# Output matmuls as pairs of 64-row tiles, scores in the middle of a step, and extra work at other steps

## What was changed

Each output matmul of 128 rows becomes two of 64 rows, one on the upper and one on the lower half of the array, which write different PSUM banks. A step has two turns, between which the banks change places, and the scores of a later step stand between the turns. The conv of a row pair stands in two halves, ahead of step 0's outputs and between the turns of step 5; row sums stand between the turns of step 7, tap products and channel products ahead of step 9. The drain waits for a whole step. The extra work of VectorE and ScalarE is moved to other steps, and the split of the taps is spread over four steps. The last four steps of the kernel, which have no scores to make, keep the 128-row matmuls.

```diff
-DRAIN_AT = 3
-NORMALISE_AT = 2
-STATS_AT, DEV_AT = 5, 16
-X_HIGH_AT, X_LOW_AT = (3, 5), (5, 7)
-ROWS_HIGH_AT = (7, 9, 11, 16)
+DRAIN_AT = 2
+NORMALISE_AT, NORMALISE_LAST_AT = 2, 9
+STATS = {0: 1, 1: 1, 2: 3, 3: 1, 4: 1, 5: 1, 6: 1, 7: 1, 8: 1, 9: 3, 10: 2}
+CHAN_AT, DEV_AT, EPS_AT, ROOT_AT = 11, 16, 1, 2
+X_HIGH_AT, X_LOW_AT = 3, 9
+ROWS_HIGH_AT = (6, 9, 9, 15)
-M12_AT, HIDDEN_D_AT, HIDDEN_C_AT, TAP_BIAS_AT = 10, 12, 13, 14
-SPLIT_TAPS_AT = 14
-CONV_AT = (0, 5)
-ROW_SUMS_AT, CHANNEL_AT, TAP_PRODUCTS_AT = 8, 9, 10
-MEAN_AT, VAR_AT = 12, 14
+M12_AT, HIDDEN_D_AT, TAP_BIAS_AT, HIDDEN_C_AT = 9, 11, 12, 12
+SPLIT_TAPS_AT = 12
+CONV_AT = 5
+ROW_SUMS_AT, TAP_PRODUCTS_AT, CHANNEL_AT = 7, 9, 9
+MEAN_AT, VAR_AT = 12, 16
...
-            def drain(p, b):
+            def drain(p, b, last=False):
...
-                    if m == 0:
-                        dve.wait_ge(summed, 2 * p + b + 1)
+                    if last and m == 0:
+                        dve.wait_ge(summed, 1)
                     else:
                         dve.wait_ge(used, TAPS * (2 * p + b + 1) + USED0)
...
+            def outputs(g, l, n, turn):
+                k, rows = l % TAPS, output_rows(l)
+                if turn == 0:
+                    pe.wait_ge(lo_done, g + 1 + LO0)
+                else:
+                    pe.wait_ge(turned, g + 1)
+                for h in range(H):
+                    for j, (w, v) in enumerate(((wh, uh), (wh, ul), (wl, uh))):
+                        for half in range(2):
+                            m = (k + turn + half) % 2
+                            part = slice(M * half, M * half + M)
+                            first = k == 0 and turn == 0 and h == 0 and j == 0
+                            if first:
+                                pe.wait_ge(drained, 2 * (n - 1) + m + 1 + DR0)
+                            ins = nc.tensor.matmul(
+                                acc[:, m, :].rearrange("p (r c) -> p r c", c=COLS)[:, rows],
+                                w[part, h, ORDER[k], m * P:(m + 1) * P], v[part, l % 4, rows, h, :],
+                                start=first, stop=False, skip_group_check=True)
+                ins.then_inc(used if turn == 1 else turned, 1)
...
-                        if not (last and l + LEAD >= IMG):
-                            scores(g + LEAD, la, p + (1 if e + LEAD >= STEPS else 0))
                         if not final:
                             if e == 0:
                                 pe.wait_ge(dsb_done, p + 1)
-                            if e in CONV_AT:
-                                count = len(slots) // len(CONV_AT)
-                                conv_slots(p + 1, (q + 1) % PAIRS, CONV_AT.index(e) * count, count,
-                                           i + 1 if q == 2 and not last else None)
-                            if e == ROW_SUMS_AT:
-                                row_sums(p + 1)
+                                conv_slots(p + 1, (q + 1) % PAIRS, 0, len(slots) // 2)
+                            if e == TAP_PRODUCTS_AT:
+                                tap_products(p + 1)
                             if e == CHANNEL_AT:
                                 channel_slots(p + 1, 0)
                                 channel_slots(p + 1, 1)
-                            if e == TAP_PRODUCTS_AT:
-                                tap_products(p + 1)
...
-                        outputs(g, l, 2 * p + e // TAPS)
+                        if last and l + LEAD >= IMG:
+                            outputs_last(g, l)
+                            continue
+                        outputs(g, l, n, 0)
+                        scores(g + LEAD, la, p + (1 if e + LEAD >= STEPS else 0))
+                        if not final:
+                            if e == CONV_AT:
+                                conv_slots(p + 1, (q + 1) % PAIRS, len(slots) // 2, len(slots) // 2,
+                                           i + 1 if q == 2 and not last else None)
+                            if e == ROW_SUMS_AT:
+                                row_sums(p + 1)
+                        outputs(g, l, n, 1)
```

More of the change, by code:

```diff
@@ L225, in build @@
         lo_done = sem("lo_done")
+        turned = sem("turned")
         used = sem("used")
@@ L463, in step @@
                 if not (last and q >= PAIRS - 2):
[L464 to L475, removed]
+                    for c in range(WIN):
+                        if e == ROWS_HIGH_AT[c]:
+                            rows_high(p + 2, (q + 2) % PAIRS, c)
+                if not (last and q == PAIRS - 1):
+                    if e == X_HIGH_AT:
+                        x_high(p + 1, (q + 1) % PAIRS, 0)
+                        x_high(p + 1, (q + 1) % PAIRS, 1)
+                    if e == M12_AT:
+                        keep_m12(p + 1)
+                    if e == HIDDEN_D_AT:
+                        hidden_d(p + 1)
+                    if e == TAP_BIAS_AT:
+                        tap_bias(p + 1)
+                    if e == HIDDEN_C_AT:
+                        hidden_c(p + 1)
             for l in range(ROLL):
@@ L615, in x_low, with split_taps @@
                                         ALU.subtract).then_inc(xcl_done, 1)
[L617 to L635, removed]
+            def split_taps(p, q, part):
+                if part == 0:
+                    dve.wait_ge(dsb_done, p + 1)
+                    nc.vector.tensor_copy(dhi[:, 0], dsb[:]).then_inc(dstep, 1)
+                if part == 1:
+                    dve.wait_ge(dstep, 3 * p + 1)
+                    nc.vector.scalar_tensor_tensor(out=dsb[:], in0=dhi[:, 0], scalar=vec[:, 6:7], in1=dsb[:],
+                                                   op0=ALU.mult, op1=ALU.add).then_inc(dstep, 1)
+                if part == 2:
+                    dve.wait_ge(dstep, 3 * p + 2)
+                    nc.vector.tensor_copy(dhi[:, 1], dsb[:]).then_inc(dstep, 1)
+                if part == 3:
+                    dve.wait_ge(dstep, 3 * p + 3)
+                    nc.vector.scalar_tensor_tensor(out=dpart[:, q % 2], in0=dhi[:, 1], scalar=vec[:, 7:8], in1=dsb[:],
+                                                   op0=ALU.mult, op1=ALU.add).then_inc(dpart_done, 1)
             def gate(g, l):
@@ L706, in _ @@
             weights_low(2)
-            split_taps(0, 0)
-            split_taps_2(0, 0)
+            for part in range(4):
+                split_taps(0, 0, part)
             def step(i, l, last):
@@ L715, in step @@
                     dve.wait_ge(xn_done, p + 1)
-                if q == 1 and e == STATS_AT + CHUNKS // 2 and not last:
+                if q == 1 and e == CHAN_AT and not last:
                     dve.wait_ge(bn_done, i + 2)
@@ L721, in step @@
                     low(g - 1, (l - 1) % IMG)
+                if not last:
+                    if q == 1 and e == CHAN_AT:
+                        chan_stats(i + 1)
+                    if q == 1 and e == DEV_AT:
+                        group_dev(i + 1)
+                    if q == 2 and e == EPS_AT:
+                        group_eps(i + 1)
+                    if q == 2 and e == ROOT_AT:
+                        group_root(i + 1)
                 if e == DRAIN_AT and not (isinstance(p, int) and p == 0):
@@ L725, in step @@
                     drain(p, 0)
[L726 to L749, removed]
+                if q == 0 and e == NORMALISE_AT:
+                    normalise(i, p + 2, 2)
+                if q >= 2 and e == NORMALISE_AT and not last:
+                    normalise(i + 1, p + 2, q - 2)
+                if e == X_LOW_AT and not (last and q == PAIRS - 1):
+                    x_low(p + 1, (q + 1) % PAIRS, 0)
+                    x_low(p + 1, (q + 1) % PAIRS, 1)
+                if q == 0 and e == NORMALISE_LAST_AT:
+                    normalise(i, p + 3, 3)
+                if SPLIT_TAPS_AT <= e < SPLIT_TAPS_AT + 4 and not (last and q == PAIRS - 1):
+                    split_taps(p + 1, q + 1, e - SPLIT_TAPS_AT)
+                if q == 1 and e in STATS and not last:
+                    done = sum(n for c, n in STATS.items() if c < e)
+                    for c in range(done, done + STATS[e]):
+                        stats(i + 1, c)
             for l in range(ROLL):
@@ L760, in _ @@
             low(B * IMG - 1, IMG - 1)
-            drain(PAIRS * B - 1, 1)
+            drain(PAIRS * B - 1, 1, last=True)
         @block.tensor
@@ L786, in scores, with output_rows, outputs_last @@
                                      skip_group_check=True).then_inc(s_done, 1)
-            def outputs(g, l, n):
+            def output_rows(l):
                 q, e = divmod(l, STEPS)
                 b, k = divmod(e, TAPS)
-                tap = ORDER[k]
-                rows = slice(1 if q == 0 and b == 0 and tap // 3 == 0 else 0,
-                             BR - 1 if q == PAIRS - 1 and b == 1 and tap // 3 == 2 else BR)
+                dy = ORDER[k] // 3
+                return slice(1 if q == 0 and b == 0 and dy == 0 else 0,
```

(11 more changed lines are left out.)

## The computation

```python
x = x + conv(_gn(x))            # _gn: 32 groups, eps 1e-5

yc = relu(einsum('bnhw,mn->bmhw', x, w_c1) + b_c1)
c = einsum('bmhw,nm->bnhw', yc, w_c2) + b_c2
yd = relu(_conv3x3(x, w_d1, b_d1))
d = einsum('bmhw,km->bkhw', yd, w_d2) + b_d2
patches = _extract_patches(x)                      # the nine 3x3 shifts
attn = 1.0 + tanh(d[:, None, :, :, :] + c[:, :, None, :, :])
out = einsum('bnkhw,onk->bohw', patches * attn, W)
```

## Where the time went without the edit

| | before |
|---|---|
| time of the profiled execution | 2256.84 us |
| its span | 2254.8 us |
| TensorE matmul busy | 2172.6 us (96%) |
| VectorE busy | 1806.5 us (80%) |
| ScalarE busy | 1583.8 us (70%) |
| GpSimd busy | 700.6 us (31%) |
| mean granted TensorE clock | 0.992 |
| chain that ended last, TensorE's share | 94% |
| ... of it output matmuls | 66% |
| ... of it score matmuls of both kinds | 11% |

### Its profile

The page is one execution under the profiler, slowest core; times in us unless marked ns, Lnnn a source line. Parts: engine busy times, 40 slices in busy tenths (PEclk is TensorE's granted clock), DMA queues, the critical chain, the costliest instruction groups (busy, mean ns, idle before and its releaser), DMA issues.

```text
span 2254.8 us, 34241 instructions
## 1 busy us (share of the span) xinstructions
PE 2172.6 (96%) x11168; PEld 880.8 (39%) x11168; DVE 1806.5 (80%) x1822; ACT 1583.8 (70%) x2117; POOL 700.6 (31%) x513
## 2 busy tenths in 40 slices
PE   2599999999999999999999999999999999999998
PEld 1244444343444444444344444444444443444333
DVE  7679777897778977788877987789777897777776
ACT  1577777777776777776777767777777777776765
POOL 1533333333333333333333333233333233333100
PEclk9699999999999999999999999999999999999999
DMA  3012111201113101131101311102111201111101
GB/s 143 19 37 76 38 38 39 95 19 38 38 39 113 38 2 37 39 112 38 38 5 36 113 38 38 39 25 89 38 38 39 94 20 38 38 38 38 38 10 47
DMA packets 27755, 107.03 MB, mean 47 GB/s; under 512 B 1824, under 2 KB 2464, under 8 KB 27296
## 3 DMA queue, kind: packets, MB, share of 16 engines
q1 hardware_dynamic: 27264, 104.47, 12.7%
q10 hardware_dynamic: 288, 0.07, 0.0%
HBM read 70.98 MB, written 33.55 MB: 46 GB/s over the span
## 4 chain that ended last, share of the span: by engine, by line
PE 94%; DVE 2%; issue 2%; POOL 1%; ACT 1%; DVEq 0%; ACTq 0%; POOLq 0%
PE acc L805 66%; PE yp L826 11%; PE sc L785 8%; PE sc L781 3%; PE yp L845 2%; PE yp L854 2%; PE yp L836 1%; ACT t L397 0%; DVE bnst L557 0%; DVE u L646 0%; POOL xt L291 0%; POOL xn L313 0%; DVE ul L654 0%; DVE wpart L510 0%; DVE xt L291 0%
## 5 line engine op out<-in xcount | busy, mean ns | idle before, releaser
L397 ACT ACTIVATE t<-sc,vec 128x512 f32<-128x512 f32 x1152 | 713.1, 658 | 598.7 <-PE sc L785 497.1
L646 DVE SCALAR_TENSOR_TENSOR u<-t,xn 128x1024 f32<-128x1024 f32 x576 | 701.9, 1219 | 406.6 <-ACT t L397 404.4
L805 PE MATMUL acc<-uh,wh 128*128 128x512 f16 (+1 forms) x2304 | 873.2, 379 | 3.1 <-DVE osb L666 3.1
L805 PE MATMUL acc<-ul,wh 128*128 128x512 f16 (+1 forms) x2304 | 868.1, 377 | 0.0
L805 PE MATMUL acc<-uh,wl 128*128 128x512 f16 (+1 forms) x2304 | 868.1, 377 | 0.0
L654 DVE TENSOR_TENSOR ul<-u,uh 128x1024 f16<-128x1024 f32 x576 | 710.0, 1233 | 0.1
L291 POOL TENSOR_TENSOR xt<-xn 128x528 f32<-128x528 f32 x248 | 383.4, 1547 | 791.8 <-DVE ul L654 527.0
L404 ACT ACTIVATE uh<-u 128x1024 f16<-128x1024 f32 x576 | 609.1, 1058 | 0.5 <-PE acc L805 0.5
L296 POOL TENSOR_TENSOR xtl<-xt,xth 128x528 f16<-128x528 f32 x248 | 302.0, 1218 | 568.8 <-DVE ul L654 563.4
L805 PEld LDWEIGHTS acc<-uh,wh 128*128 128x128 f16 x2304 | 225.4, 98 | 358.4 <-issue 122.7
L805 PEld LDWEIGHTS acc<-uh,wl 128*128 128x128 f16 x2304 | 225.4, 98 | 267.0
(11 more groups left out here) (73 smaller groups left out, 825.5 us busy)
## 6 DMA issues: line engine op xcount, KB each, us to landing
xraw<-in_x_dram SPq DMA_DIRECT2D x32, 1024.0 KB, 8.9
osb<-in_x_dram SPq DMA_DIRECT2D x32, 1024.0 KB, 5.2
out_dram<-osb SPq DMA_DIRECT2D x32, 1024.0 KB, 4.0
wstage<-in_w_out_dram SPq DMA_DIRECT2D x1, 1280.0 KB, 13.9
osb<-in_w_out_dram SPq DMA_DIRECT2D x1, 1024.0 KB, 15.3
uh<-in_w_d_dram SPq DMA_DIRECT2D x1, 576.0 KB, 3.7
dsel<-in_delta_dram SPq DMA_DIRECT2D x1, 576.0 KB, 11.9
gavg<-in_group_avg_dram ACTq DMA_DIRECT2D x1, 64.0 KB, 3.5
```

The costliest lines, as they stand in the source:

```text
L397: nc.scalar.activation(t[:, :, h, :], sc[:, h, :].rearrange("p (r c) -> p r c", c=COLS), ACT.Tanh, bias=vec[:, 2 + h:3 + h]).then_inc(t_do ...
L646: nc.vector.scalar_tensor_tensor(out=u[:, l % 2].rearrange("p (r c) -> p r c", c=COLS), in0=t[:].rearrange("p r h c -> p (r h) c"), scalar ...
L805: ins = nc.tensor.matmul(into, w[:, h, tap, cols], v[:, l % 4, rows, h, :], start=(k == 0 and h == 0 and j == 0), stop=(k == TAPS - 1 and ...
```

## Timing with the edit

Run time went down by 2.5%.

The changed kernel takes 2200.01 us (median of four runs, 2193.39 to 2201.97) against 2255.84 us: a ratio of 0.9748, 95% interval 0.9726 to 0.977, 56 us less. The profiled execution took 2198.33 us, its span is 2196.2 us.

The account below looks back on a forecast made before the run. The prediction took TensorE to bound the kernel and summed 2256 - 108 + 18 = 2166 us, 8 in 10 between 2130 and 2225 us; faster 0.88, within 0.2% 0.03, slower 0.09.

Parts of the forecast that it names:

- this mechanism: Plain steps: scores and outputs of one tile shape save 0.21 us per step, 121 us over 576 steps, taken as 108 us.
- a slower pace of paired tiles: Output pairs: conv pairs take 0.229 us against 0.216; a small part may come with pairs as such, 10 us back.
- the cycle of two tanh (ScalarE) and a gate (VectorE): Steps with extra VectorE work: the 2.54 us cycle is closer to a 2.81 us step; 8 us back, drains included.
- the drains: Both output halves now wait for them before a new sum; part of the 8 us given back with the cycle.
- the list of what gives time back: Two things: paired tiles' pace, 10 us, and the tanh and gate cycle with drains, 8 us; 18 us in the sum.
- The strongest way to the other side: Output pairs all at 0.229 us (93 us back), VectorE-ScalarE cycle stalls TensorE 40 us: about 2281 us; slower given 0.09.

## Looking back

### Why the prediction was right in direction and range, and what it missed

**The main cause.** The kernel became 56 us faster (2255.84 to 2200.01 us) since the score matmuls no longer change TensorE's tile shape in every step. A plain step fell from 3.02 to 2.84 us; with the output matmuls alone put back to 128 rows, in the new order, it is 3.02 us again, and the kernel takes 2286.67 us instead of 2200.01. The forecast of 2166 us had this mechanism. It took 108 us for it; the row pairs (18 steps with their conv) inside an image shrank by 3.0 us on average, and 32 of them make 96 us.

**The terms that give back in every step.** The forecast put 10 us on a slower pace of paired tiles, and 8 us on the cycle of two tanh (ScalarE) and a gate (VectorE) and on the drains. The pace is about right in size and wrong in place: distances inside a turn stay at 0.216 us, and it is the first ones behind the scores that take 0.23 us, 0.02 to 0.03 us in a step. That is already in the 96 us, so gain and pace together were forecast as 98 us and came as 96. The drains cost nothing new: waits for them ahead of outputs are 2.4 us in the whole kernel, after 3.1 us before. VectorE itself waits longer ahead of them, 51.1 us in all instead of 6.3, but TensorE does not wait for it. Inside an image the cycle kept up: past the first steps of the kernel TensorE waits for a tanh only at the borders.

**The step that failed is the list of what gives time back.** It looked at plain steps and row pairs, and left out the borders between images, where the loops over the images turn (each engine's program jumps back to the start of its loop). The six row pairs over a turn should have shrunk by 3.0 us each and grew by 21.7 us in all instead, so 40 us came back there: 96 - 40 = 56. The border without a turn shrank by 3.0 us. With TensorE's and ScalarE's loops written out, the kernel took 2165.18 us, 35 us less than the change.

**How the loss arises.** Each engine stops where its loop turns: ScalarE 4.3 to 4.5 us and then 1.5 to 1.7 us (seen with TensorE's loop written out), TensorE 2.5 to 3.0 us, VectorE 2.5 to 2.9 us (seen with the loops of both others written out). In the changed kernel the six row pairs over a turn exceed the border without one by 44.7 us in all. TensorE stands idle in 33.9 us of them; most of the rest, about 9 us by an estimate from the granted clock (0.93 over 26 us at five of the six turns), is half clock behind these waits. Before, the scores of step 4 stood ahead of the conv of step 0, ScalarE did their tanh while TensorE was at the conv, and its turn, one step behind, lay under the rest of the conv and the outputs of step 0. The change put these scores behind the conv; ScalarE's turn comes after it, when TensorE needs its next tanh. TensorE's own stop became visible as well (0.31 to 0.76 us before), in part because the second half of a step now waits for the first, so less work is queued when its program comes to the turn: with the last step of an image as before, this stop fell from 2.5-3.0 us to 1.2-1.6 us. Why it did not fall to its old size is open. But the stops overlap, and ScalarE's ends last: with TensorE's loop alone written out, 2196.2 us, almost nothing was won, and with ScalarE's written out too, 2165.18 us, most of the loss was gone. Turning ScalarE's and VectorE's loops one step earlier, ahead of the tanh that waits for the conv anyway, gave 2177.38 us. The Trainium skill (Runtime: NRT & Kernel Launch, section Instruction fetch mechanics) says that a taken branch to code outside the fetched window has to fetch its target before execution goes on. The stops go with the loop and move with its turn, which agrees; that it is the fetch for which an engine waits there, no run here shows by itself.

**The strongest way to the other side** was that all output pairs go at the conv's pace and VectorE and ScalarE stall TensorE for 40 us. The first did not happen: output pairs go at 0.216 us. The second is near the size that came, by another cause: the turns of the loops, not extra work in steps. That the time fell inside the forecast range is therefore partly luck: nothing that the range was made of stood for these turns.

### What to carry to other kernels

Where matmuls of two tile shapes alternate, bring them to one shape: each change cost 0.10 us here, and pairs of half-row tiles that write different banks ran as fast as full matmuls. Before an order is changed, see what covers each engine's loop turn: it is a stop of some microseconds that belongs where the engine has nothing to do, and a change that gains in every step can lose a part of it at every turn. When several engines stop at the same border, the one that ends last decides, and mending another gained next to nothing here (2196.2 us instead of 2200.01).

### What the runs showed of the hardware

- The turn of a loop stops ScalarE longer than TensorE: 4.3 to 4.5 us, with a second stop of 1.5 to 1.7 us between the two tanh that follow, against 2.5 to 3.0 us.
- TensorE's stop hardly depends on the program's length: 2.26 to 2.66 us with 11168 matmuls (the output matmuls at 128 rows, in the new order), 2.48 to 2.98 us with 18032.
- After idle stretches of TensorE the half clock can follow. In the changed kernel's first border the conv that takes 4.13 us at full clock took 5.51 us behind 2.98 us of idle time, and 5.74 and 5.75 us behind 2.76 and 2.67 us at two others; at the three turns with 2.48 to 2.55 us it stayed at full clock. The length of the stop alone does not decide it: with the output matmuls at 128 rows the conv took 5.75 us behind a stop of 2.26 us and 4.1 us behind one of 2.35 us.
